# Second attention: last value products by tile, last normalisations on VectorE, token copies later in their step

**Trace summary.** How to read it: one execution, slowest core, us unless ns; L and a number is a source line. 1 busy time by engine, 2 the same in 40 slices (tenths; PEclk the granted TensorE clock), 3 DMA queues, 4 the chain that set the end, 5 groups by cost and what they waited for, 6 DMA issues and landing times.

```text
span 604.5 us, 9652 instructions; the slowest of 8 cores (602.3 to 604.5 us)
## 1 busy us (share of the span) xinstructions
PE 574.0 (95%) x3507; PEld 475.5 (79%) x3507; DVE 342.3 (57%) x847; ACT 323.7 (54%) x685; POOL 320.1 (53%) x246
## 2 busy tenths in 40 slices
PE   6999999899999989999999989899999999999976
PEld 5888887777666656888888779789998998989765
DVE  5555101548778724653322676686776777676643
ACT  3543323523666663533332566867676676766751
POOL 3687654500123450585554472867696768656411
PEclk9899999999999999999999999999999999999999
DMA  8732310085544211732210482242343234331000
GB/s 230 218 105 104 80 26 2 2 139 107 105 96 80 57 33 52 243 106 104 79 26 2 119 243 57 65 110 72 93 119 106 74 100 128 84 88 52 2 1 35
DMA packets 29183, 53.54 MB, mean 89 GB/s; under 512 B 9040, under 2 KB 9936, under 8 KB 29008
## 3 DMA queue, kind: packets, MB, share of 16 engines
q1 hardware_dynamic: 28896, 52.53, 32.9%
q10 hardware_dynamic: 240, 0.39, 0.4%
HBM read 44.65 MB, written 0.52 MB: 75 GB/s over the span
## 4 chain that ended last, share of the span: by engine, by line
PE 61%; DVE 7%; ACT 4%; issue 1%; DMA 1%; SPq 0%; DVEq 0%; ACTq 0%
PE ps L689 10%; PE ps L1904 7%; PE ps L1999 6%; PE ps L706 5%; PE ps L1972 5%; PE ps L1935 5%; PE ps L1918 4%; PE ps L1891 3%; PE ps L1268 3%; PE ps L1006 3%; DVE ps L1373 2%; PE ps L1947 2%; PE ps L1237 2%; PE ps L1166 2%; PE ps L1211 2%
## 5 line engine op out<-in xcount | busy, mean ns | idle before, releaser
L838 DVE SCALAR_TENSOR_TENSOR f_h<-ps,f_bias,f_silu 128x512 f32<-128x512 f32 (+1 forms) x24 | 16.8, 704 | 107.1 <-ACT f_silu L801 107.1
L861 POOL TENSOR_TENSOR f_lo<-f_raw,f_hi 128x1024 fp32r<-128x1024 f32 (+1 forms) x23 | 55.2, 2399 | 34.2 <-ACT f_hi L765 24.3
L689 PE MATMUL ps<-xh,f_hi 128*128 128x512 f32 (+1 forms) x176 | 68.0, 386 | 0.6 <-DVE xl L470 0.6
L1373 DVE CUSTOM_DVE_ANT_0 ps<-ps,a_causal 128x512 f32<-128x512 f32 (+3 forms) x128 | 58.6, 519 | 16.2 <-PE ps L1211 16.1
L689 PE MATMUL ps<-xl,f_hi 128*128 128x512 f32 (+1 forms) x176 | 67.7, 385 | 0.0
L689 PE MATMUL ps<-xh,f_lo 128*128 128x512 f32 (+1 forms) x176 | 67.6, 384 | 0.0
L886 POOL TENSOR_TENSOR f_hl<-f_h,f_hh 128x512 fp32r<-128x512 f32 (+1 forms) x24 | 30.3, 1266 | 58.9 <-ACT f_hh L806 58.9
L1870 POOL TENSOR_TENSOR r_al<-r_raw,r_ah 128x512 fp32r<-128x512 f32 x40 | 51.0, 1298 | 13.1 <-DVE r_ql L2257 12.2
L801 ACT ACTIVATE f_silu<-ps,f_bias 128x512 f32<-128x512 f32 (+1 forms) x24 | 15.4, 652 | 78.5 <-PE ps L689 76.1
L1470 ACT ACTIVATE a_p<-ps 128x512 f32<-128x512 f32 (+1 forms) x96 | 43.6, 529 | 22.1 <-PE ps L1245 22.1
L2250 POOL TENSOR_TENSOR r_t<-r_t,r_sw 128x512 f32<-128x512 f32 x22 | 28.3, 1286 | 49.4 <-DVE r_sw L2088 49.4
(11 more groups left out here) (208 smaller groups left out, 1727.8 us busy)
## 6 DMA issues: line engine op xcount, KB each, us to landing
r_raw<-in_at_w SPq DMA_DIRECT2D x80, 256.0 KB, 2.9
f_raw<-in_ffn_w SPq DMA_DIRECT2D x18, 769.0 KB, 5.2
a_raw<-in_at_w SPq DMA_DIRECT2D x10, 256.0 KB, 6.1
a_q<-a_qh SPq DMA_DIRECT2D x14, 128.0 KB, 4.3
x<-in_x SPq DMA_DIRECT2D x4, 256.0 KB, 5.1
a_k<-a_kh SPq DMA_DIRECT2D x16, 64.0 KB, 2.7
r_rope<-in_rope SPq DMA_DIRECT2D x1, 1024.0 KB, 8.6
a_q<-a_ql SPq DMA_DIRECT2D x7, 128.0 KB, 4.7
```

The lines of the kernel that those rows point to most:

```text
L689: last = self.nc.tensor.matmul(pr.ps[:, bank, tok], w[buf][:, cols], x[:, c, tok], start=(c == 0 and a == 0), stop=(c == C - 1 and a == 2))
L861: self.nc.gpsimd.tensor_tensor(lo[:, part], raw[:, part], hi[:, part].bitcast(F32), ALU.subtract).then_inc(self.gu_lo, 1)
L1373: self.nc.vector.tensor_tensor_reduce(scored, scored, pr.a_causal[:, P * (TB - 1 - q):], 1.0, -3e38, ALU.add, ALU.max, pr.a_nmax[:, g % 2, ...
```

**Timings so far.**

| what | value |
|---|---|
| median of three runs | 618.87 us |
| profiled execution, its own time | 606.3 us |
| its span, slowest core | 604.5 us |
| spans of the 8 cores | 602.3 to 604.5 us |
| TensorE busy | 574.0 us, 95% |
| VectorE / ScalarE / GpSimd busy | 57% / 54% / 53% |
| share of TensorE in the chain that ended last | 61% |
| second attention in the span | about 360 to 590 us |

**Task.**

```python
def _L1_attn_ref(x, wq, wk, wv, wo):          # 32 query heads, 8 key/value heads of 128
    q = q * cos + _rotate_half(q) * sin
    k = k * cos + _rotate_half(k) * sin
    scores = jnp.einsum('bhtd,bhsd->bhts', q, k) * (1.0 / np.sqrt(HD))
    scores = jnp.where(mask, scores, -jnp.inf)
    att = jax.nn.softmax(scores, axis=-1)
    out = jnp.einsum('bhts,bhsd->bhtd', att, v)
    return out @ wo

x = x + 0.5 * _L0_ffn_ref(_layernorm(x), ..., L0_ffn_b_down)
x = x + _L0_attn_ref(_layernorm(x), ...)
x = x + 0.5 * _L0_ffn_ref(_layernorm(x), ..., L0_ffn_b_down)
x = x + 0.5 * _L1_ffn_ref(_layernorm(x), ...)
x = x + _L1_attn_ref(_layernorm(x), L1_attn_wq, L1_attn_wk, L1_attn_wv, L1_attn_wo)
x = x + 0.5 * _L1_ffn_ref(_layernorm(x), ...)
```

**Change tried.**

- The value products of the last pair of heads are made one token tile after the other, into two PSUM banks (the usual one and the one of the fills), and each tile has its own cast to a high part, its own subtraction to a low part and its own semaphore count. Before, one cast took both tiles.
- The probabilities of heads 30 and 31 are normalised by VectorE, right behind the inverse of the sums; all others by ScalarE, as before.
- In step 1, ScalarE copies the tokens into PSUM at the end of the step, behind the rounding of the rotated queries, the normalisation of head 2 and the swapped copy of a query pair; before, these three came behind the token copies.
- The bias of the gated FFN has a transfer with a semaphore of its own, issued ahead of the first attention's loads; before, it was one of three tables under one semaphore. A semaphore of the FFN's norm that nothing uses is left out.

```diff
--- before.py
+++ after.py
@@ -241,6 +241,7 @@
         self.deviated = 0
         self.first_in = sem("first_in")
         self.tables_in = sem("tables_in")
+        self.bias_in = sem("bias_in")
         self.halved = sem("halved")
         self.x_out = sem("x_out")
 
@@ -266,9 +267,9 @@
                 sp.dma_start(self.x[:, m, :], io["x"][P * m:P * m + P, :]).then_inc(self.x_in[m], 16)
             stages[0].load_rest(sp)
             stages[0].sync_first(sp)
+            sp.dma_start(self.hb0[:], io["ffn_bd"].partition_broadcast(P)).then_inc(self.bias_in, 16)
             stages[1].sync_first(sp)
             sp.dma_start(self.maskf[:], io["mask"]).then_inc(self.tables_in, 16)
-            sp.dma_start(self.hb0[:], io["ffn_bd"].partition_broadcast(P)).then_inc(self.tables_in, 16)
             sp.dma_start(self.hb1[:], io["deq_b"].partition_broadcast(P)).then_inc(self.tables_in, 16)
             for s in stages:
                 s.sync(sp)
@@ -533,7 +534,7 @@
     def halve_biases(self, act):
 
         nc = self.nc
-        act.wait_ge(self.tables_in, 48)
+        act.wait_ge(self.tables_in, 32)
         nc.scalar.mul(self.hb1[:], self.hb1[:], 0.5).then_inc(self.halved, 1)
         nc.scalar.copy(self.maskb[:], self.maskf[:]).then_inc(self.halved, 1)
 
@@ -568,7 +569,7 @@
         self.pr, self.nc, self.x, self.x_out, self.hb = pr, pr.nc, pr.x, pr.x, hb
         self.w, self.w_gu_last, self.w_d_last = w, w_gu_last, w_d_last
         sem = pr.sem
-        self.norm = Norm(sem, f"{tag}_norm")
+        self.norm = Norm(sem, f"{tag}_norm", bias=False)
         self.small = sem(f"{tag}_small")
         self.zeroed = sem(f"{tag}_zeroed")
         self.tail = sem(f"{tag}_tail")
@@ -840,7 +841,7 @@
                                                     in1=pr.f_silu[:, par, tok],
                                                     op0=ALU.add, op1=ALU.mult).then_inc(self.h, 1)
             if i == 0:
-                dve.wait_ge(pr.tables_in, 48)
+                dve.wait_ge(pr.bias_in, 16)
                 for t in range(TB):
                     self.seed(dve, t)
             if i > 0:
@@ -1770,6 +1771,7 @@
     NORM_BANK, SMALL_BANK = 0, 2
     SPACED, APART = False, True
     S1, S0, TA, TC, O, W, Y = 0, 1, 2, 3, 4, 5, 6
+    LAST_O = O, W
 
     AHEAD_BANKS = (O, W, Y, Y + 1, W, O)
     tiles, tiles_out = NT, QT
@@ -1962,6 +1964,9 @@
         after(pe, self.o_lo, q)
         if q == 0:
             pe.wait_ge(self.taken, self.ahead)
+        if q == H1 // 2 - 1:
+            self.last_values(pe, q)
+            return
         both = pr.ps[:, self.O, :].rearrange("p (h n) -> p h n", h=2)
         for k in range(TB):
             d = slice(HD1 * (g % 2), HD1 * (g % 2) + HD1)
@@ -1973,6 +1978,23 @@
                                         stop=(k == TB - 1 and a == 2))
         last.then_inc(self.out, 1)
 
+    def last_values(self, pe, q):
+
+        pr, g = self.pr, q // 2
+        pe.wait_ge(self.taken, len(self.fills))
+        d = slice(HD1 * (g % 2), HD1 * (g % 2) + HD1)
+        for t in range(QT):
+            both = pr.ps[:, self.LAST_O[t], :].rearrange("p (h n) -> p h n", h=2)
+            for k in range(2 * t + 2):
+                ph, pl = (pr.r_pah, pr.r_pal) if k < 2 else (pr.r_pbh, pr.r_pbl)
+                at = max(OWN * k, P * t)
+                reached = slice(at, P * t + P) if k < 2 else slice(at - P, P)
+                ph, pl, out = ph[:, k % 2, :, reached], pl[:, k % 2, :, reached], both[:, :, at:P * t + P]
+                for a, v, p in ((0, pr.r_vh, ph), (1, pr.r_vl, ph), (2, pr.r_vh, pl)):
+                    last = self.nc.tensor.matmul(out, v[:, g // 2 % 2, k, d], p, start=(k == 0 and a == 0),
+                                                 stop=(k == 2 * t + 1 and a == 2))
+            last.then_inc(self.out, 1)
+
     def out_parts(self, q):
 
 
@@ -1980,7 +2002,8 @@
         views = (pr.ps[:, self.O, :], pr.r_oth[:, q % 2, :], pr.r_otl[:, q % 2, :])
         if q < H1 // 2 - 1:
             return [views]
-        return [[v.rearrange("p (h t n) -> p h t n", h=2, n=P)[:, :, t, :] for v in views] for t in range(QT)]
+        return [[v.rearrange("p (h t n) -> p h t n", h=2, n=P)[:, :, t, :]
+                 for v in (pr.ps[:, self.LAST_O[t], :], *views[1:])] for t in range(QT)]
 
     def results(self, pe, q, tiles):
 
@@ -2089,8 +2112,8 @@
 
     def out_lo(self, dve, q):
         pr = self.pr
-        dve.wait_ge(self.o_hi, q + 1)
-        for src, hi, lo in self.out_parts(q):
+        for n, (src, hi, lo) in enumerate(self.out_parts(q)):
+            dve.wait_ge(self.o_hi, q + n + 1)
             self.nc.vector.tensor_tensor(lo, src, hi.bitcast(F32), ALU.subtract).then_inc(self.o_lo, 1)
 
     def vector(self, dve):
@@ -2120,6 +2143,8 @@
             self.probs_lo(dve, h)
             if h + 1 < H1:
                 self.invert(dve, h + 1)
+            if self.NORMED_BY_DVE <= h + 1 < H1:
+                self.normalise_late(dve, h + 1)
             if h == 0:
 
                 self.take(dve, ("k", 1))
@@ -2149,6 +2174,16 @@
         for t, at, wide in ((1, 2 * P, SEQ), (0, 0, 2 * P)):
             p = pr.r_p[:, par, at:at + wide]
             self.nc.scalar.activation(p, p, ACT.Copy, scale=pr.r_inv[:, par, t:t + 1]).then_inc(self.prob, 1)
+
+    NORMED_BY_DVE = H1 - 2
+
+    def normalise_late(self, dve, h):
+
+        pr, par = self.pr, h % 2
+        dve.wait_ge(self.inv, h + 1)
+        for t, at, wide in ((1, 2 * P, SEQ), (0, 0, 2 * P)):
+            p = pr.r_p[:, par, at:at + wide]
+            self.nc.vector.tensor_scalar(p, p, pr.r_inv[:, par, t:t + 1], None, ALU.mult).then_inc(self.prob, 1)
 
     def probs_hi(self, act, h):
         for n, (src, hi, _) in enumerate(self.turned_views(h)):
@@ -2182,8 +2217,9 @@
         self.nc.scalar.copy(self.rotated_parts(fill)[0], self.pr.r_t[:, r % 2, :]).then_inc(self.t_hi, 1)
 
     def out_hi(self, act, q):
-        act.wait_ge(self.out, q + 1)
-        self.nc.scalar.copy(self.pr.r_oth[:, q % 2, :], self.pr.ps[:, self.O, :]).then_inc(self.o_hi, 1)
+        for n, (src, hi, _) in enumerate(self.out_parts(q)):
+            act.wait_ge(self.out, q + n + 1)
+            self.nc.scalar.copy(hi, src).then_inc(self.o_hi, 1)
 
     def ahead_scalar(self, act):
         first = self.pr.halves(NT)[0]
@@ -2225,17 +2261,17 @@
                 self.exponentials(act, h + 1)
             if h == 0:
                 self.fetch(act, ("k", 1))
+            if h - 1 in self.fill_of_step:
+                self.rotated_hi(act, self.fill_of_step[h - 1])
+            if h + 1 < self.NORMED_BY_DVE:
+                self.normalise(act, h + 1)
+            if h in self.fill_of_step:
+                self.fetch(act, self.fill_of_step[h])
             if h == 1:
-                act.wait_ge(pr.tables_in, 48 + 16 * NT)
+                act.wait_ge(pr.tables_in, 32 + 16 * NT)
                 for t in range(QT):
                     act.wait_ge(self.y, t + 1)
                     pr.seed(nc.scalar.copy, self, t)
-            if h - 1 in self.fill_of_step:
-                self.rotated_hi(act, self.fill_of_step[h - 1])
-            if h + 1 < H1:
-                self.normalise(act, h + 1)
-            if h in self.fill_of_step:
-                self.fetch(act, self.fill_of_step[h])
         self.out_hi(act, H1 // 2 - 1)
         pr.load_table(act, ACT.Sqrt)
         pr.fetch_tokens(act, self, range(QT - 1))
```

**After the run.** The kernel now needs 0.78% less time.

| | before | after |
|---|---|---|
| median of 8 runs | 619.21 us | 608.94 us |
| lowest | 607.11 us | 602.27 us |
| ratio, runs without slowed cores | 1 | 0.9922 (0.9900 to 0.9944) |

0.78% less is about 4.7 us of 607 (3.4 to 6.1 by the interval), a little over twice the 2.15 us that were forecast. In some executions some cores run at a mean granted clock near 0.95 and take some 15 us more, so spans and the stretches of the second attention are read from cores above 0.985, which in the profiled execution after are cores 0 to 3, 6 and 7.

The account below looks back on a forecast made before the run. TensorE was taken to set the end at all three places, so only its idle time could be won: 1.2 + 0.35 + 0.6 = 2.15 us, from the profiled 606.3 to about 604.2; predicted 604.5 us, range 601.5 to 616.

Parts of the forecast that it names:

- the three terms of the second attention: Last value products 1.2 us, normalisation 0.35 us and token copies 0.6 us, all idle time of TensorE to be won.
- making the last value products tile by tile: End of second attention: tile 0's cast and subtraction end under tile 1's products; 1.2 us off, 1.0 if short products cost.
- VectorE's normalisation of head 31: Before head 31's transposes: VectorE takes about 0.75 us where ScalarE takes 1.12, so 0.35 us off.
- Head 30's normalisation: Second attention, head 30: its transposes do not wait, so moving its normalisation brings nothing.
- the later token copies: Step 1: two copies, 1.11 us, moved behind the swap TensorE waits 0.68 us for, delay only slack work; 0.6 us off.
- the term of the bias: FFN bias, early transfer with its own semaphore: put at nothing, as TensorE was said not to wait near it.
- TensorE does not wait near it: At the FFN bias: the claim that TensorE has no wait there, the ground for forecasting no gain.

**Why the prediction was wrong.**

The forecast was 2.15 us less. The median span of the cores whose mean clock stayed above 0.985 fell by 4.35 us, from 603.6 to 599.25: 2.75 with the parts in the second attention alone, 1.6 with the bias part alone.

**What was right: the three terms of the second attention.** The forecast put 1.2 us on making the last value products tile by tile, because TensorE stood 1.22 us for a cast and a subtraction of both tiles at once. The stretch from the first value product to the first result product went from 3.36 to 2.15 us: 1.21. It put 0.35 us on VectorE's normalisation of head 31; TensorE's idle time before the transposes of head 31 went from 1.82 to 1.45, and the stretch from the last value products but one to these transposes from 7.11 to 6.75: 0.36. VectorE scales 512 and 256 columns in 0.75 us, ScalarE in 1.12. Head 30's normalisation, put at nothing, brought nothing: its transposes had no wait before. It put 0.6 us on the later token copies, for a wait of 0.68 us; the stretch from the value products of pair 0 to those of pair 1 went from 14.79 to 14.17: 0.62. The sum, 2.19 against 2.15, is right, but it is only half of what was measured. The closeness of the last term is partly luck: on core 2 the product that had waited came 0.90 us sooner after the value products of pair 0, and 0.3 us of that was gone again by those of pair 1.

**What was wrong: the term of the bias, set to nothing.** The failed step was "TensorE does not wait near it", about the early transfer of the first FFN's bias with a semaphore of its own. This is the main cause of the miss, and nearly two fifths of the measured gain: with the bias part alone the median span fell from 603.6 to 602.0 us, and the first FFN's stretch took 92.88 us on all eight cores, against 94.37 to 95.18 on seven of eight before (median 94.62, so 1.7 us more). On core 0 before, VectorE stood 5.71 us for the last of three tables under one semaphore, although it needed only the bias, the second of them, and TensorE's first down product waited 2.07 us for VectorE. The rows read ahead are those of core 2, the slowest of the profiled execution, and core 2 is the one core that did not wait. It was late for another reason: its first products ran at half clock, as TensorE's timelines of the kernel before show, first core 0:

```profile
16.64 0.62 PE L671 MATMUL ps<-xh,f_lo 128*128 128x256 f32 x4
17.10 0.62 PE L671 MATMUL ps<-xl,f_hi 128*128 128x256 f32 x4
```

and core 2:

```profile
17.65 1.05 PE L671 MATMUL ps<-xh,f_lo 128*128 128x256 f32 x4
18.50 1.05 PE L671 MATMUL ps<-xl,f_hi 128*128 128x256 f32 x4
```

Four products start every 0.45 us on core 0 and every 0.85 on core 2, whose granted clock was 0.50 from 16 to 20 us. Its first full-width gate product came at 23.10 us, on the others at 19.08 to 20.87, and when VectorE was ready to seed, at 24.5, the last table had landed (24.2). So the slowest core hid a wait that all others had: it was 2.2 to 4.0 us later than they at the gate, and that stood in place of their 1.7. This lateness is not the kernel's: after the change the granted clock from 16 to 20 us was 0.64 on core 3 and 1.00 on core 2.

Why the bias came late: SyncE issued it behind four loads of 256 KB for the first attention and a table of 192 KB, and it landed 12.4 to 15.7 us after its issue. It is itself a transfer of 256 KB, as it is copied to all 128 partitions, and the 16 DMA engines had no time to spare (busy share 0.96 to 1.01 from 8 to 24 us on core 2). The timeline of SyncE's issues, core 0, before:

```profile
5.16 2.66 SPq L1694 DMA_DIRECT2D a_raw<-in_at_w  x4
7.86 0.60 SPq L270 DMA_DIRECT2D maskf<-in_mask  x1
8.50 0.56 SPq L271 DMA_DIRECT2D hb<-in_ffn_bd  x1
9.11 0.51 SPq L272 DMA_DIRECT2D hb<-in_deq_b  x1
```

and after:

```profile
5.70 0.74 SPq L270 DMA_DIRECT2D hb<-in_ffn_bd  x1
```

8.50 and 15.7 us to landing make 24.2, 5.70 and 12.4 make 18.1; the seeding was ready to start at 22.0 and 22.8. Over all eight cores the bias landed at 20.4 to 24.2 us before and at 16.6 to 20.4 after, and the seeding was ready at 20.6 to 24.5 and 20.6 to 22.8: late on part of the cores before, in time on all after. The last of the three tables landed at 22.6 to 27.7 us before, which is why a semaphore shared with it costs too. With the semaphore of its own alone, six of eight cores still took 94.2 to 94.7 us; with the early issue alone the median was 94.62. The Trainium skill, in "DMA: Bandwidth & Descriptors", section "Queues, rings and completion order", says that each DMA engine consumes the descriptors of its ring in order. By that, the bias would spend less time in the queue when it is issued ahead of the four loads. On core 0 it did (12.4 us against 15.7), but the median of the eight cores was 14.9 us after and 13.4 before, so what moved the landing forward is the issue itself, 3.4 us earlier in the median. What held the transfer up once it was issued was not isolated.

**What is left: about half a microsecond.** The attention parts alone took 2.75 us off the median span, and their three stretches show 2.19. A part of this has a cause that the traces show. In the profiled execution before, three of eight cores had a longer last step: from the last transposes to the last value products 3.54 to 3.71 us instead of 2.39. On core 4 TensorE's products ran at half clock after its wait of 1.81 us, as its timeline shows:

```profile
576.39 0.40 PE L1999 MATMUL ps<-r_oh,r_otl 128*128 128x512 f32 x1
578.60 0.98 PE L1947 MATMUL ps<-ident,r_p 128*128 128x128 f32 x4 [1.81 <-ACT r_p L2151]
579.36 0.64 PE L1952 MATMUL ps<-ident,r_p 128*128 128x128 f32 x2
579.65 0.78 PE L1999 MATMUL ps<-r_oh,r_oth 128*128 128x512 f32 x1
```

The last row is a product of 512 columns in 0.78 us, that of 576.39 took 0.40; the granted clock of this stretch, 578 to 582 us, was 0.60, and on core 2 with the same wait it was 1.00. From the transposes to the first of the last results it cost 1.2 us (6.94 us against 5.75). Over the profiled executions of the four kernels that end as the kernel before does (that kernel, and the three with all or half of the bias part and nothing else), 8 of 32 cores had it; of the two with the new end, none of 16. 1.2 us on a quarter of the cores is 0.3 us on average, and more for a metric that takes the slowest core. That the shorter wait is what keeps the clock up was not isolated: no kernel had the normalisation alone. The other 0.3 us is within what the cores differ by: from the first attention product to the value products of pair 0, which no part touches, the cores read took 272.6 to 274.2 us over all six kernels. The bias wait could bring the same loss: with the attention parts alone, one core's clock fell to 0.57 behind a wait of 2.44 us in the first FFN, whose stretch took 97.10 us there, while on another it stayed 1.00 behind 2.06 us. The Trainium skill, in "TensorE: Matmul & The Clock Gate", section "What's actually happening", says that the engine runs at 1.2 GHz after it has been idle, at 2.4 GHz once it has been busy, and that how many products run at the lower level varies from run to run. The trace agrees in that products of 512 columns behind the wait took up to 0.78 us on some cores and 0.39 to 0.48 on others.

**What to carry to other kernels.**

Before a part of a change is put at nothing, look at that place on every core, and not only on the slowest: the slowest core may be slow for a chance of its own, which hides what all others wait for. A table that is needed early should be issued ahead of loads that are needed late, and should not share a semaphore with tables that nobody needs yet; here each half alone brought little or nothing, and both together 1.7 us. Three waits that ended last on TensorE were priced here to within 0.02 us from the rows, where the work in front of them was only reordered, cut in two or moved to another engine.

**What was not expected of the hardware.**

The four operations of VectorE that seed the FFN's PSUM banks with tokens and bias, each 128x512, took 2.51 us together where they started late, at 27.7 us on core 0 before, and 5.79 to 5.80 us where they started at once, beside GpSimd's subtractions; GpSimd's own 128x1024 subtraction took 2.39 us without them and 2.84 with them. So both were slower side by side. This is a part of why VectorE's wait of 5.71 us cost TensorE only 2.07, and why, with the semaphore of its own alone, a seeding that started 2.00 us late at 23.17 and took 5.83 us still made TensorE wait twice. What the two share was not tried.
